# FFN input scaled and split by halves of the tokens instead of halves of the channels; GpSimd's bias and value passes begin when a whole chunk is normalized

## The chip, the cores and the metric

The kernel runs on one core of a Trainium2 chip. The core has five engines with a queue of instructions each: TensorE (PE, with its weight loads shown apart as PEld), VectorE (DVE), ScalarE (ACT), GpSimd (POOL) and SyncE (SP, which here only issues DMAs). Engines wait for each other through semaphores. The metric is the time of one execution on the device, in microseconds (us).

## The reference

Two sequences of 1024 tokens with 512 channels pass four residual layers, each behind a layer norm without weights:

```
x = x + attn_a(layernorm(x))     # 4 heads, sigmoid scores, causal
x = x + ffn(layernorm(x))        # f = 0
x = x + attn_b(layernorm(x))     # 32 heads, softmax with linear position bias, one shared key/value head
x = x + ffn(layernorm(x))        # f = 1, the same weights
# ffn(h):
routing   = softmax(h @ gate_w.T)             # 8 experts
in_scale  = routing @ in_channel_scale        # tokens x 512
out_scale = routing @ out_channel_scale       # tokens x 512
ffn       = (h * in_scale) @ sign(weight).T * out_scale + bias
```

All of it is float32. The FFN product is made in two parts for precision: the scaled input is split into a rounded part `h_hi` and the remainder `h_lo`, and both are multiplied with the sign matrix and summed.

## The kernel before

The kernel works on one sequence `b` (0, then 1) after the other. A tile `t` is 128 tokens, a chunk `c` is four tiles (512 tokens), so a sequence has two chunks. A layer norm is named by `l`: 0 before attention a, 1 before FFN f = 0, 2 before attention b, 3 before FFN f = 1.

The order of the work is written out by hand in `plan()` as one list of events. Each engine walks this list and emits its own part, so the list fixes the order on every queue. A "unit" is an event for which PE fills a PSUM buffer (three double banks `pair0` to `pair2` in rotation, and one single bank); ACT or DVE then empties it. PE fills the next unit on a buffer only when the one before on it was taken.

A chunk's norm: DVE makes the statistics, GpSimd the reciprocal root (L662), DVE four passes of one tile each (L1116), `xn = (x - mean) * rstd`. For l = 1 and 3 GpSimd adds the FFN's bias to the residual `x`, a tile at a time, as soon as that tile is normalized (L668); for l = 0 it makes attention a's values `va` in the same way (L676). GpSimd's other work is in the same queue: the causal masks of attention a (L687), and at the start the padding of the key weights (L653). PE turns `xn` around by transposes (L906), ACT copies the result to `xnT` (L764).

An FFN chunk, from there: PE makes the router's logits (L924), ACT and DVE the softmax, PE transposes the routing (L930), ACT copies it to `rT` (L779). Two "ins" units follow, `kp` = 0 and 1, each for two of the four blocks of 128 channels and all 512 tokens: PE makes `in_scale` by two products (L937), DVE multiplies it with the normalized input into `hf` (L1196), ACT rounds that into `h_hi` (L786), DVE subtracts for `h_lo` (L1200). Then come four "out" units, one a tile: PE makes `out_scale` (L943), then eight products with the sign matrix (L946), four with `h_hi` and four with `h_lo`. The first out unit of a chunk waits at L942 until both remainders are there. ACT and DVE finish a tile (L791, L1207, L1210: times `out_scale`, plus the biased `x`).

What `plan()` puts between ins and out units differs. For f = 0 other PE work stands between them: in chunk 0 the weighted sums of attention a (L856) and scores (L915), in chunk 1 the query products of attention b (L954). For f = 1, chunk 0, the units lie one by one between the groups of attention b's softmax. For f = 1, chunk 1, scores of the next sequence stand between them in b = 0 (L915) and nothing in b = 1, where this is the end of the program. So there are eight FFN chunks, named (b, f, c) below.

At the end of a sequence, finished tiles are stored, and the next sequence's tiles are loaded to the same place.

## Time and profile before

| | |
|---|---|
| three runs | 1105.69, 1111.13, 1111.61 us (median 1111.13) |
| profiled execution | 1109.19 us, of which the span from first to last instruction is 1107.5 us |
| PE busy | 927.9 us (84%) |
| DVE busy | 623.0 us (56%) |
| ACT busy | 453.8 us (41%) |
| POOL busy | 122.1 us (11%) |
| mean granted clock of PE | 0.92 of full speed |

Busy shares are means over stages that differ. Attention b's softmax takes the larger part of each sequence (roughly 200 to 500 us and 740 to 1055 us of the span); norms, attention a and the FFN chunks lie before and after it, and in each of these stages another engine is waited for. A row of the timeline gives start, length, engine, line, operation, tiles and shapes, the count of merged instructions, and in brackets how long the engine had been idle and who ended that. The chain of waits is followed back from the last instruction, at each step to what released it.

### The profile page before, as it was taken

The numbers are of one execution on the slowest core, as the hardware profiler recorded it, in microseconds if no ns is written. First come the engines' busy times: TensorE is split into PE (matmuls) and PEld (weight loads), VectorE is DVE, ScalarE is ACT, GpSimd is POOL, SyncE is SP. The second block draws the span as 40 slices with busy tenths as digits, with TensorE's granted clock in tenths as the row PEclk, the third lists the DMA queues.
The fourth block names the chain that finished last, engine by engine and source line by source line (L and its number), as shares of the span: only waits on it lengthen the run. The fifth ranks groups of instructions, "written<-read, shape, count | busy, mean of one in ns | idle before, by whom it ended". The sixth has DMA issues, their size and how long they took to land.

```text
span 1107.5 us, 13987 instructions
## 1 busy us (share of the span) xinstructions
PE 927.9 (84%) x5631; PEld 497.8 (45%) x5631; DVE 623.0 (56%) x885; ACT 453.8 (41%) x548; POOL 122.1 (11%) x165
## 2 busy tenths in 40 slices
PE   3899988788988888897859997887988888879965
PEld 2675744443333333443636674534433333334443
DVE  5443534775877768533344243638766885883223
ACT  1334222053464564666313322212445455556711
POOL 4530301100000000201404102020000000010020
PEclk9899989789999999898887897897999999999976
DMA  8000006250040000001020000453101300000101
GB/s 235 1 1 1 1 8 107 40 79 2 1 76 4 1 3 1 2 22 56 1 76 1 1 1 0 67 87 54 28 2 29 50 2 2 1 2 1 38 0 38
DMA packets 36730, 31.02 MB, mean 28 GB/s; under 512 B 9765, under 2 KB 31281, under 8 KB 36602
## 3 DMA queue, kind: packets, MB, share of 16 engines
q1 hardware_dynamic: 30464, 25.71, 12.2%
q10 hardware_dynamic: 6202, 4.42, 1.5%
q8 instruction: 45, 0.74, 0.3%
q14 instruction: 19, 0.16, 0.0%
HBM read 8.61 MB, written 4.19 MB: 12 GB/s over the span
## 4 chain that ended last, share of the span: by engine, by line
PE 61%; DVE 13%; issue 12%; ACT 10%; POOL 2%; ACTq 1%; DMA 1%; DVEq 0%; POOLq 0%
PE aux L870 12%; PE pair L1012 9%; ACT pb L823 7%; PE pair L915 6%; PE aux L1038 5%; PE pair L946 5%; PE aux L856 4%; PE pair L979 4%; DVE nmx L1237 3%; PE pair L954 3%; PE pair L924 2%; DVE xn L1116 2%; DVE st L1147 2%; DVE mx L1237 2%; PE aux L1028 2%
## 5 line engine op out<-in xcount | busy, mean ns | idle before, releaser
L823 ACT ACTIVATE pb<-pair 128x1024 f32<-128x1024 f32 x288 | 287.2, 1026 | 254.2 <-PE pair L1012 157.3
L1237 DVE TENSOR_REDUCE mx<-pair 128x2 f32<-128x1024 f32 (+3 forms) x216 | 243.9, 1180 | 43.8 <-PE pair L979 32.9
L1012 PE MATMUL pair<-qs,kst_all 64*128 64x512 f32 x576 | 138.0, 498 | 32.6 <-ACT pb L823 32.0
L870 PE MATMUL aux<-pb,vb 128*32 128x512 f32 x1152 | 157.1, 617 | 0.1
L979 PE MATMUL pair<-kst_all,qs 64*128 64x512 f32 (+3 forms) x768 | 145.5, 426 | 7.5 <-DVE nmx L1237 3.5
L1012 PEld LDWEIGHTS pair<-qs,kst_all 64*128 64x128 f32 x576 | 53.0, 191 | 138.0 <-ACT pb L823 70.0
L662 POOL TENSOR_TENSOR rstd<-ve,neghalf 128x4 f32<-128x4 f32 x16 | 16.2, 1015 | 766.2 <-DVE ve L1109 766.2
L1237 DVE TENSOR_REDUCE nmx<-pair 128x2 f32<-128x768 f32 (+3 forms) x88 | 93.7, 1121 | 11.8 <-PE pair L990 11.5
L979 PEld LDWEIGHTS pair<-kst_all,qs 64*128 64x128 f32 x768 | 72.6, 201 | 40.2 <-DVE mx L1237 20.0
L915 PE MATMUL pair<-work,xnT 128*128 128x512 f32 (+1 forms) x192 | 78.5, 556 | 3.7 <-DVE work L1155 3.4
L906 PE MATMUL pair<-ident,xn 128*128 128x128 f32 x256 | 43.1, 325 | 37.2 <-DVE xn L1116 37.2
L856 PE MATMUL aux<-work 128*128 128x128 f32 x576 | 69.1, 281 | 5.2 <-issue 5.2
L946 PE MATMUL pair<-wT,h_split 128*128 128x512 f32 x256 | 73.1, 431 | 0.0
L954 PE MATMUL pair<-xnT,wqkv 128*128 128x512 f32 x128 | 66.7, 681 | 4.9 <-ACT xnT L764 4.9
L856 PEld LDWEIGHTS aux<-work 128*128 128x128 f32 x576 | 67.7, 197 | 6.7 <-issue 6.5
L1116 DVE TENSOR_SCALAR xn<-x,mv,rstd 128x512 f32<-128x512 f32 x64 | 51.7, 870 | 20.4 <-POOL rstd L662 20.4
L1038 PE MATMUL aux<-wo,xnT 128*128 128x512 f32 x128 | 60.8, 619 | 1.8 <-ACT xnT L811 1.8
L764 ACT ACTIVATE xnT<-pair 128x1024 f32<-128x1024 f32 x28 | 28.4, 1025 | 80.3 <-PE pair L906 80.3
L946 PEld LDWEIGHTS pair<-wT,h_split 128*128 128x128 f32 x256 | 49.0, 202 | 17.5 <-issue 8.2
L915 PEld LDWEIGHTS pair<-work,xnT 128*128 128x128 f32 x192 | 39.8, 217 | 37.2 <-issue 29.4
L906 PEld LDWEIGHTS pair<-ident,xn 128*128 128x128 f32 x256 | 35.5, 169 | 46.8 <-issue 31.1
L986 PE MATMUL pair<-after_q,place 64*128 64x128 bf16 (+2 forms) x352 | 48.4, 271 | 0.0
(142 smaller groups left out, 920.5 us busy)
## 6 DMA issues: line engine op xcount, KB each, us to landing
qs<-qT_hi SPq DMA_DIRECT2D x128, 64.0 KB, 2.4
x<-in_L_attn_a_x_dram SPq DMA_DIRECT2D x8, 512.0 KB, 3.7
qs<-narrow SPq DMA_DIRECT2D x32, 128.0 KB, 4.3
out_dram<-x SPq DMA_DIRECT2D x8, 512.0 KB, 2.8
qs<-q_early SPq DMA_DIRECT2D x32, 64.0 KB, 2.4
qs<-h_split SPq DMA_DIRECT2D x32, 64.0 KB, 2.4
signs<-in_L_ffn_weight_dram ACTq DMA_DIRECT2D x1, 1024.0 KB, 7.4
wqkv<-in_L_attn_b_Wqkv_dram ACTq DMA_DIRECT2D x8, 128.0 KB, 5.3
```

The lines of the kernel that those rows point to most:

```text
L823: eng.activation(pb[:, n % NPB, :, :], bank[:, :, :], ACT.Exp).then_inc(act_took, 1)
L856: mm = eng.matmul(aux[n % 2][:, lo:lo + P], aw[m % 2][:, i, lo:lo + P], va[:, i, h * P:(h + 1) * P], start=(i == 0), stop=(i == t))
L870: mm = eng.matmul(aux[0][j * QR:(j + 1) * QR, :], vb[:, kt, :], pb[:, exp_index[u["k"]] % NPB, i, :], start=(kt == 0), stop=(kt == qt), ti ...
L906: mm = eng.transpose(bank[:, kt // 2, at:at + P], xn[:, t, kt * P:(kt + 1) * P], ident[:, :])
L915: mm = eng.matmul(bank[:, i - i0, w:CH], xnT[:, h, i * P:(i + 1) * P], qT[:, h, c * CH + w:(c + 1) * CH], start=True, stop=True)
L946: mm = eng.matmul(bank[:, 0, :], h[:, kt, t % TPC * P:(t % TPC + 1) * P], wT[:, kt, :], start=(m == 0), stop=(m == len(parts) - 1))
L954: mm = eng.matmul(bank[:, 0, :], wqkv[:, kt, k * P:(k + 1) * P], xnT[:, kt, c * CH:(c + 1) * CH], start=(kt == 0), stop=(kt == KT - 1))
L979: mm = eng.matmul(bank[:, i, a * w:(a + 1) * w], qs[mine, qt // 2 % NQS, g + a, qt % 2 * P:(qt % 2 + 1) * P], kst[qt // 2][mine, c * CH:c ...
L1012: mm = eng.matmul(bank[:, i, :], kst[qt // 2][mine, kt * P:(kt + 1) * P], qs[mine, qt // 2 % NQS, g:g + GQ, qt % 2 * P:(qt % 2 + 1) * P], ...
L1038: mm = eng.matmul(bank[:, 0, :], attT[:, kt * P:(kt + 1) * P], wo[:, kt, :], start=(kt == 0), stop=(kt == KT - 1))
L1116: eng.tensor_scalar(xn[:, t, :], x[:, t, :], mv[:, t, 0:1], rstd[:, t:t + 1], ALU.subtract, ALU.mult).then_inc(xn_ready, 1)
L1237: eng.tensor_reduce(o, bank[:, :, 0:n * w].rearrange("p j (a w) -> p j a w", a=n), AX.X, ALU.max, negate=True).then_inc(dve_took, 1)
```

## The change

Three things are changed. First, an ins unit is now a half of the tokens (`th` = 0 and 1, two tiles each) with all four blocks of channels, instead of a half of the channels with all tokens. PE makes it with four products of 256 columns instead of two of 512. Second, DVE multiplies for both halves first and subtracts for both afterwards, and the out units wait by halves: `out_scale` (the product of L943) waits for nothing of the split any more, the four products with `h_hi` wait for the half's rounding, the four with `h_lo` for its subtraction. Third, GpSimd's bias and value passes of a chunk begin when all four tiles of it are normalized.

```diff
-        in_xn = xn[:, TPC:2 * TPC, :].rearrange("p (a b) n -> p a b n", a=2)
-        hf = [in_xn, area(2 * NQS_WORDS + TPC * CH, 2, 2, CH)]
+        hf = [xn[:, TPC:2 * TPC, :], area(2 * NQS_WORDS + TPC * CH, KT, CH)]
...
# GpSimd, after_norm
-                for t in range(TPC):
-                    tile = TPC * c + t
-                    if l in (1, 3):
-                        eng.wait_ge(bias_copied, 1)
-                        eng.wait_ge(xn_ready, normed(b, l, tile))
+                if l in (1, 3):
+                    eng.wait_ge(bias_copied, 1)
+
+                    eng.wait_ge(xn_ready, normed(b, l, TPC * c + TPC - 1))
+                    for tile in range(TPC * c, TPC * (c + 1)):
                         eng.tensor_tensor(x[:, tile, :], x[:, tile, :], bias_bc[:, :], ALU.add).then_inc(biased, 1)
# GpSimd, stage_a_values
+                eng.wait_ge(xn_ready, normed(b, 0, TPC * c + TPC - 1))
                 for t in range(TPC * c, TPC * (c + 1)):
-                    eng.wait_ge(xn_ready, normed(b, 0, t))
                     eng.tensor_tensor(va[:, t, :], xn[:, t, :], vbc[:, :], ALU.mult).then_inc(va_ready, 1)
# ScalarE, ins
-                    eng.activation(h_hi[:, 2 * kp:2 * kp + 2, :], hf[c][:, kp, :, :], ACT.Copy).then_inc(hi_ready, 1)
+                    eng.activation(h_hi[:, :, mine], hf[c][:, :, mine], ACT.Copy).then_inc(hi_ready, 1)
# TensorE, ins
-                    for i in range(2):
-                        k = 2 * kp + i
-                        mm = eng.matmul(bank[:, i, :], scales[:, 0, k * P:(k + 1) * P], rT[:, c * CH:(c + 1) * CH],
-                                        start=True, stop=True)
+                    lo = c * CH + th * CH // 2
+                    for k in range(KT):
+                        at = k % 2 * CH // 2
+                        mm = eng.matmul(bank[:, k // 2, at:at + CH // 2], scales[:, 0, k * P:(k + 1) * P],
+                                        rT[:, lo:lo + CH // 2], start=True, stop=True)
# TensorE, out
-                    if t % TPC == 0:
-                        eng.wait_ge(lo_ready, 2 * ffn_index(b, f, t // TPC) + 2)
                     eng.matmul(bank[:, 1, :], rT[:, t * P:(t + 1) * P], scales[:, 1, :], start=True, stop=True)
-                    parts = [(h, kt) for h in (h_hi, h_lo) for kt in range(KT)]
...
+                    split = 2 * ffn_index(b, f, t // TPC) + t % TPC // 2 + 1
+                    for h, ready in ((h_hi, hi_ready), (h_lo, lo_ready)):
+                        if t % 2 == 0:
+                            eng.wait_ge(ready, split)
+                        for kt in range(KT):
+                            mm = eng.matmul(bank[:, 0, :], h[:, kt, t % TPC * P:(t % TPC + 1) * P], wT[:, kt, :],
+                                            start=(h is h_hi and kt == 0), stop=(h is h_lo and kt == KT - 1))
# VectorE, ins
-                    eng.tensor_tensor(hf[c][:, kp, :, :], bank[:, :, :],
-                                      norm_T(2 * f + 1, c)[:, 2 * kp:2 * kp + 2, :], ALU.mult).then_inc(dve_took, 1)
-
-                    eng.wait_ge(hi_ready, 2 * ffn_index(b, f, c) + kp + 1)
-                    eng.tensor_tensor(h_lo[:, 2 * kp:2 * kp + 2, :], hf[c][:, kp, :, :],
-                                      h_hi[:, 2 * kp:2 * kp + 2, :].bitcast(F32), ALU.subtract).then_inc(lo_ready, 1)
+                    mine = slice(th * CH // 2, (th + 1) * CH // 2)
+                    eng.tensor_tensor(hf[c][:, :, mine], bank[:, :, :].rearrange("p a (b q) -> p (a b) q", b=2),
+                                      norm_T(2 * f + 1, c)[:, :, mine], ALU.mult).then_inc(dve_took, 1)
+                    if th == 1:
+
+                        for th in range(2):
+                            mine = slice(th * CH // 2, (th + 1) * CH // 2)
+                            eng.wait_ge(hi_ready, 2 * ffn_index(b, f, c) + th + 1)
+                            eng.tensor_tensor(h_lo[:, :, mine], hf[c][:, :, mine], h_hi[:, :, mine].bitcast(F32),
+                                              ALU.subtract).then_inc(lo_ready, 1)
```

On DVE, in the last FFN chunk (1, 1, 1), `hf` lies in `work`, `h_hi` and `h_lo` both in `h_split`. Before:

```order
L1137 COPY rstk<-rt_hi 128x8x8 [waits rt_split]
L1138 TENSOR_TENSOR rstk<-rt,rt_hi 128x8x8
L1196 TENSOR_TENSOR work<-pair1,xnT 128x1024 [waits filled]
L1200 TENSOR_TENSOR h_split<-work,h_split 128x1024 [waits hi_ready]
L1196 TENSOR_TENSOR work<-pair2,xnT 128x1024 [waits filled]
L1200 TENSOR_TENSOR h_split<-work,h_split 128x1024 [waits hi_ready]
L1207 TENSOR_TENSOR work<-pair0,work 128x512 [waits os_ready]
```

And in the changed kernel (whose lines are numbered a little higher):

```order
L1140 COPY rstk<-rt_hi 128x8x8 [waits rt_split]
L1141 TENSOR_TENSOR rstk<-rt,rt_hi 128x8x8
L1200 TENSOR_TENSOR work<-pair1,xnT 128x4x256 [waits filled]
L1200 TENSOR_TENSOR work<-pair2,xnT 128x4x256 [waits filled]
L1207 TENSOR_TENSOR h_split<-work,h_split 128x4x256 [waits hi_ready] x2
L1214 TENSOR_TENSOR work<-pair0,work 128x512 [waits os_ready]
```

The second multiplication moved ahead of the first subtraction; the number of instructions and their sizes are the same.

On PE, in the same chunk, before:

```order
L937 MATMUL pair1<-narrow 128x512 [waits act_took]
L937 MATMUL pair1<-narrow 128x512
L937 MATMUL pair2<-narrow 128x512 [waits dve_took]
L937 MATMUL pair2<-narrow 128x512
L943 MATMUL pair0<-narrow 128x512 [waits lo_ready,act_took]
L946 MATMUL pair0<-wT,h_split 128x512 x8
L943 MATMUL pair1<-narrow 128x512 [waits dve_took]
L946 MATMUL pair1<-wT,h_split 128x512 x8
```

And in the changed kernel:

```order
L939 MATMUL pair1<-narrow 128x256 [waits act_took]
L939 MATMUL pair1<-narrow 128x256 x3
L939 MATMUL pair2<-narrow 128x256 [waits dve_took]
L939 MATMUL pair2<-narrow 128x256 x3
L943 MATMUL pair0<-narrow 128x512 [waits act_took]
L949 MATMUL pair0<-wT,h_split 128x512 [waits hi_ready]
L949 MATMUL pair0<-wT,h_split 128x512 x3
L949 MATMUL pair0<-wT,h_split 128x512 [waits lo_ready]
L949 MATMUL pair0<-wT,h_split 128x512 x3
L943 MATMUL pair1<-narrow 128x512 [waits dve_took]
L949 MATMUL pair1<-wT,h_split 128x512 x8
```

The wait for `lo_ready` moved five products back, and a wait for `hi_ready` came in; the third out unit has the same two waits for the second half.

On GpSimd no instruction moves past another; in the queue's last norm chunk the one wait for `xn_ready` stands ahead of the first bias pass alone, and is for the fourth tile.

## Rows read from the trace of the kernel before

**Rows 1.** The page's chain that ended last, by engine, shares of the span

```profile
PE 61%; DVE 13%; issue 12%; ACT 10%; POOL 2%; ACTq 1%; DMA 1%; DVEq 0%; POOLq 0%
```

**Rows 2.** Who line 943's engine sat idle for: us in total, times

```profile
  DVE h_split L1200: 12.8, 4
```

**Rows 3.** The chain in order of time: start us, us, engine, tile, line

```profile
479.52 1.24 DVE xn L1196
480.78 1.06 ACT h_split L786
481.87 1.24 DVE h_split L1200
483.70 3.55 PE pair L946 x8
489.69 2.04 PE pair L946 x8
...
558.30 3.15 PE pair L946 x8
...
1082.92 1.24 DVE work L1196
...
1090.88 3.71 PE pair L946 x8
```

**Rows 4.** Timeline of PE, first out units of (0,0,1), (0,1,0), (1,1,1)

```profile
160.69 0.49 PE L943 MATMUL pair<-narrow 64*128 64x512 f32 x1
...
483.24 0.46 PE L943 MATMUL pair<-narrow 64*128 64x512 f32 x1 [2.11 <-DVE h_split L1200]
...
1090.12 0.76 PE L943 MATMUL pair<-narrow 64*128 64x512 f32 x1 [6.38 <-DVE h_split L1200]
```

**Rows 5.** Windows: length, busy us of PE, PEld, DVE, ACT, POOL, then PE's clock

```profile
483.80:487.20 3.40, 3.40 (x10) 2.16 (x10) 0.00 (x0) 0.00 (x0) 0.00 (x0) 0.51 0.00 0
```

**Rows 6.** Timeline of DVE and POOL: passes of the two alone and beside each other

```profile
124.26 1.91 DVE L1116 TENSOR_SCALAR xn<-x,mv,rstd 128x512 f32<-128x512 f32 x4 [1.14 <-POOL rstd L662]
...
522.91 4.96 POOL L676 TENSOR_TENSOR work<-xn,vbc 128x512 f32<-128x512 f32 x4 [9.60 <-PE aux L870]
...
535.08 3.83 DVE L1116 TENSOR_SCALAR xn<-x,mv,rstd 128x512 f32<-128x512 f32 x4 [1.23 <-POOL rstd L662]
535.77 5.50 POOL L668 TENSOR_TENSOR x<-x,bias_bc 128x512 f32<-128x512 f32 x4 [0.83 <-DVE xn L1116]
...
538.84 0.68 DVE L1163 TENSOR_TENSOR x<-aux,x 128x512 f32<-128x512 f32 x1
```

**Rows 7.** Timeline of PE: transposes that wait for the third and fourth tile

```profile
133.45 0.63 PE L906 MATMUL pair<-ident,xn 128*128 128x128 f32 x4 [0.58 <-DVE xn L1116]
134.77 0.66 PE L906 MATMUL pair<-ident,xn 128*128 128x128 f32 x4 [0.69 <-DVE xn L1116]
...
456.81 0.66 PE L906 MATMUL pair<-ident,xn 128*128 128x128 f32 x4 [0.60 <-DVE xn L1116]
...
537.65 0.63 PE L906 MATMUL pair<-ident,xn 128*128 128x128 f32 x4 [0.81 <-DVE xn L1116]
...
1068.73 1.09 PE L906 MATMUL pair<-ident,xn 128*128 128x128 f32 x4 [0.54 <-DVE xn L1116]
```

**Rows 8.** Timeline of the first 50 us, DVE, POOL and PE

```profile
17.39 3.82 DVE L1116 TENSOR_SCALAR xn<-x,mv,rstd 128x512 f32<-128x512 f32 x4 [1.14 <-POOL rstd L662]
...
23.48 1.67 DVE L1155 TENSOR_SCALAR work<-xnT,wqk 128x512 f32<-128x512 f32 x4 [2.27 <-ACT xnT L764]
...
41.41 2.00 POOL L687 TENSOR_SCALAR_AFFINE_SELECT work<-work 128x128 f32<-128x128 f32 x8
42.53 4.57 PE L856 MATMUL aux<-work 128*128 128x128 f32 x20 [5.22 <-issue]
```

**Rows 9.** Timeline of PE: matmuls with 8 and with 512 moving columns

```profile
77.09 3.71 PE L924 MATMUL pair<-gateT,work 128*128 128x8 f32 x32 [0.33 <-ACT work L764]
...
549.90 1.16 PE L937 MATMUL pair<-narrow 64*128 64x512 f32 x4 [0.77 <-ACT narrow L779]
```

More of the change, by code:

```diff
@@ L780, in _ @@
                 elif kind == "ins":
-                    b, f, c, kp = args
+                    b, f, c, th = args
+                    mine = slice(th * CH // 2, (th + 1) * CH // 2)
                     eng.wait_ge(*took_at(u))
-                    if c >= 1 and kp == 0:
+                    if c >= 1 and th == 0:
                         eng.wait_ge(filled, unit_of["out", b, f, TPC * c - 1]["k"] + 1)
-                    eng.activation(h_hi[:, 2 * kp:2 * kp + 2, :], hf[c][:, kp, :, :], ACT.Copy).then_inc(hi_ready, 1)
+                    eng.activation(h_hi[:, :, mine], hf[c][:, :, mine], ACT.Copy).then_inc(hi_ready, 1)
                 elif kind == "out":
@@ L931, in _ @@
                 elif kind == "ins":
-                    _, f, c, kp = args
-                    if kp == 0:
+                    _, f, c, th = args
+                    if th == 0:
                         eng.wait_ge(*took_at(unit_of["rT", b, f, c]))
-                    for i in range(2):
-                        k = 2 * kp + i
-                        mm = eng.matmul(bank[:, i, :], scales[:, 0, k * P:(k + 1) * P], rT[:, c * CH:(c + 1) * CH],
-                                        start=True, stop=True)
+                    lo = c * CH + th * CH // 2
[3 more added lines that the diff above has]
+                                        rT[:, lo:lo + CH // 2], start=True, stop=True)
                 elif kind == "out":
                     _, f, t = args
-                    if t % TPC == 0:
-                        eng.wait_ge(lo_ready, 2 * ffn_index(b, f, t // TPC) + 2)
                     eng.matmul(bank[:, 1, :], rT[:, t * P:(t + 1) * P], scales[:, 1, :], start=True, stop=True)
-                    parts = [(h, kt) for h in (h_hi, h_lo) for kt in range(KT)]
-                    for m, (h, kt) in enumerate(parts):
-                        mm = eng.matmul(bank[:, 0, :], h[:, kt, t % TPC * P:(t % TPC + 1) * P], wT[:, kt, :],
-                                        start=(m == 0), stop=(m == len(parts) - 1))
+                    split = 2 * ffn_index(b, f, t // TPC) + t % TPC // 2 + 1
[5 more added lines that the diff above has]
+                                            start=(h is h_hi and kt == 0), stop=(h is h_lo and kt == KT - 1))
                 elif kind == "q":
@@ L1190, in _ @@
                 elif kind == "ins":
-                    _, f, c, kp = args
-                    if f == 1 and c == 0 and kp == 0:
+                    _, f, c, th = args
+                    if f == 1 and c == 0 and th == 0:
                         for a in range(NT // 2):
                             eng.wait_ge(stack_moved[a], 16 * 28 * (b + 1))
-                    eng.tensor_tensor(hf[c][:, kp, :, :], bank[:, :, :],
-                                      norm_T(2 * f + 1, c)[:, 2 * kp:2 * kp + 2, :], ALU.mult).then_inc(dve_took, 1)
-                    eng.wait_ge(hi_ready, 2 * ffn_index(b, f, c) + kp + 1)
-                    eng.tensor_tensor(h_lo[:, 2 * kp:2 * kp + 2, :], hf[c][:, kp, :, :],
-                                      h_hi[:, 2 * kp:2 * kp + 2, :].bitcast(F32), ALU.subtract).then_inc(lo_ready, 1)
+                    mine = slice(th * CH // 2, (th + 1) * CH // 2)
[3 more added lines that the diff above has]
+                        for th in range(2):
+                            mine = slice(th * CH // 2, (th + 1) * CH // 2)
+                            eng.wait_ge(hi_ready, 2 * ffn_index(b, f, c) + th + 1)
+                            eng.tensor_tensor(h_lo[:, :, mine], hf[c][:, :, mine], h_hi[:, :, mine].bitcast(F32),
+                                              ALU.subtract).then_inc(lo_ready, 1)
                 elif kind == "out":
```

## The prediction

> **What bounds the kernel now.** I read the page's chain first, then the chain in order of time, then the waits of the lines that the change touches, then the timeline around each of those waits. The chain lies on PE for 61% of the span, on DVE for 13% and on ACT for 10% [rows 1]. So an edit to DVE, ACT or GpSimd pays only where PE stands still for it. The reader should look for two such standstills.
>
> The first is in front of the out units. PE sat idle before line 943 four times for a subtraction of DVE, 12.8 us together [rows 2]. There the chain shows a series that runs on one engine at a time: multiplication 1.24, rounding 1.06, subtraction 1.24 us [rows 3]. The four places are the FFN chunks (0,1,0), (1,1,0), (0,1,1) and (1,1,1). In the four chunks of f = 0 the first out unit has no idle time at all, for other PE work fills the gap; (0,0,1) stands for them, beside two that wait [rows 4].
>
> The second is in front of the transposes. Four normalizing passes take 1.91 us where GpSimd does nothing, and 3.83 us where it works on the same chunk: the first two keep their pace, the last two take nearly a microsecond longer each [rows 6]. PE waits for those two tiles [rows 7].
>
> Behind the first kind of standstill PE's clock is at the lower of its two levels: 0.51 of full speed behind the gap at 483, where the lower level is 1.2 of 2.4 GHz [rows 5]. Eight sign products take 3.55, 3.15 and 3.71 us there and 2.04 us at the upper level [rows 3].
>
> **The change part by part.**
>
> *Ins and out units.* Before, the series is multiply, round, subtract, twice over, and the first sign product waits for all six steps. Afterwards the second multiplication stands directly behind the first, beside the first rounding; the first subtraction follows it, beside the second rounding. PE needs two steps for its first four products and three DVE steps for the next four.
>
> Chunks (0,1,0) and (1,1,0): the two ins units are some 5 us apart, so the first half is rounded long before. After the second multiplication (479.52 to 480.76 [rows 3]) DVE now makes the first subtraction until about 482.0. PE is free at 481.13 (483.24 less its gap of 2.11 [rows 4]), makes `out_scale` (0.4 us) and four sign products (four times 0.23 us at the upper level), reaches the remainder at 482.5 and doesn't wait. The gap goes. The next eight products took 3.55 us instead of 2.04 [rows 3] because PE's clock was low behind that gap [rows 5]; with PE busy up to there I expect the upper level, 1.5 us. That is 3.6 us, and 3.5 in (1,1,0), whose gap and slow products are alike.
>
> Chunk (0,1,1): of the 12.8 us, 2.2 are left for it (12.8 - 2 x 2.1 - 6.4 [rows 2, 4]). The six steps last some 7.1 us from the first multiplication on, so PE, busy with scores, comes to its out unit 4.9 us after that start. The first subtraction now ends 3.6 us after it, the second 4.8, and PE waits no more. The slow products behind it cost another 1.5 us over two units (3.15 instead of 2.04 us for the first eight [rows 3], the rest on either side). 3.7 us.
>
> Chunk (1,1,1), the end of the program: from the start of the first multiplication at 1082.92 [rows 3], the second ends at 1085.3, the first rounding at 1085.2, the first subtraction at 1086.4. The clock was low here and I leave it so, and four sign products last 1.85 us (half of 3.71 [rows 3]), from 1085.3 to 1087.15 with `h_hi`, to 1089.0 with `h_lo`. Before, the eighth ended at 1094.6. That is 5.6 us; the second unit may still run at the low level for a part, where before it ran at the upper, so I take 5.0.
>
> Sum: 15.8 us. Bounds: gaps alone without the clock, 2.1 + 2.1 + 2.2 + 3.8 = 10.2; 17 with everything.
>
> The products of 256 columns are not in the trace. Four of 512 took 1.16 us; products with 8 columns, where the weights alone set the pace, come every 0.116 us [rows 9]. Four of 256 cost between 4 x 0.116 = 0.46 us, what two of 512 cost, and 0.9 us if columns and weights add up. I take 0.05 us at each exposed chunk, 0.2 together (0 to 2). DVE's and ACT's instructions keep their number and size. In the f = 0 chunks the shorter series is hidden by the same PE work as before: nothing, and nothing is lost while that work is longer than the series.
>
> *Bias and value passes later.* Eleven of the sixteen norm chunks have a GpSimd pass beside them. In each the third and fourth pass get 0.96 us shorter ((3.83 - 1.91)/2 [rows 6]). It counts where PE waited: 0.58 + 0.69 us in the second norm of sequence 0 (134 us) and as much in that of sequence 1, 0.60 at 456.81, 0.81 + 0.69 at 537 and as much at 995, 0.54 + 0.24 at 1068 [rows 7]. Together 6.9 us (bounds 5 and 11: at most 1.9 us at each of the six). The other norms lie beside PE work or, at the start, behind a table load of ACT: nothing.
>
> The passes begin 1.2 us later, but without DVE they take 4.96 instead of 5.50 us [rows 6], so they end 0.8 us later. Nobody waits for a bias so soon. Queued behind them on GpSimd are masks and the next root. And DVE's next instructions can now meet them. Line 1163, which reads PSUM, keeps its 0.68 us beside a GpSimd pass [rows 6]. The scaling of attention a's queries doesn't have that: it is the same kind of instruction as a normalizing pass, and in the first chunk it starts at 23.48 us [rows 8]. The value passes now run until 24.4 there: the normalizing passes begin at 17.39 [rows 8] and take 1.91, a start of 0.15 and 4.96 follow [rows 6]. A held DVE pass ends some 0.3 us after the GpSimd pass that held it (538.9 against two passes from 535.77 [rows 6]), so the first query pass ends at 24.7 instead of 24.0, and PE's scores wait for it: 0.7 us lost. A chunk later GpSimd is itself late: value passes end some 1.5 us later, and behind them stand the padding copies, which meet DVE's casts, and the masks at 41.41, for which PE waits 5.22 us before 42.53 [rows 8]. I take 1.5 us for this place, the 0.7 within it; bounds 0.7 and 4 (the padding wholly behind DVE's casts and a longer stretch at the low clock). In the norm at 580 us the same collision may eat the 0.2 us won there or cost 0.7: I take 0.
>
> The Trainium skill says in "SBUF — State Buffer", section "Who interferes with whom", that such a DVE instruction and a GpSimd one hold one pair of ports in turn, for the whole instruction. By this, four GpSimd passes with two DVE passes between them would take 4.96 + 2 x 0.46, about 5.9 us. The trace has 5.50 [rows 6], so the lock isn't quite as strict here. By the rule the first query pass would end at 24.9 instead of 24.7, and the sum would be 0.2 us less.
>
> *Sum.* -15.8 - 6.9 + 1.5 + 0.2 = -21.0 us. The profiled execution took 1109.19 us (span 1107.5 and 1.7 around it), so 1088.2. Its time lies 1.9 us under the median of the runs, 1111.13, and within their spread of 6 us; I predict 1088.
>
> **The rivals.**
>
> *The waits go, the clock doesn't come back.* For it: the level before a stretch depends on what PE did, and the softmax around it moves too. Against it: PE would be busy without a gap at 481 to 483. Without the 4.5 us of clock in three chunks: 1092.7. Chance 0.15.
>
> *ACT takes over in the softmax tail.* Out units of (0,1,0) and (1,1,0) lie between exponentials; if ACT's exponentials set the pace there, PE's 7.1 us and the 2.1 us of norms at 456 and 995 come back as waits. Against it: the chain runs through PE's out products there [rows 3]. 1088.2 + 9.2 = 1097.4. Chance 0.07.
>
> *The change doesn't do what it says:* half of the out units' inputs come early, but the first product with `h_lo` still comes as late as before, as the first subtraction now stands behind the second multiplication. That is so if the ins units are so far apart that the second multiplication is late anyway. Then only norms gain, less the start: 1109.2 - 5.2 = 1104. The 1.24 us steps speak against it. Chance 0.05.
>
> *Slower: GpSimd's passes hold DVE.* Each of the 44 moved passes can hold one DVE pass for 0.96 us. If all hold one on the chain, that is 42 us against 22.7 us won: 1129. It decides from 24 held passes on. For it: the two query scalings and the casts at the start. Against it: behind most norms DVE next reads PSUM or waits for PE. Chance 0.03. The Trainium skill ("SBUF — State Buffer", "Who interferes with whom") names a DVE operation with two inputs in SBUF, as the subtractions are, as a further kind that meets GpSimd's reads. In this trace the bias passes are through several microseconds before a subtraction starts, so by that rule too nothing is added.
>
> **How the numbers follow.** Forecast 0.70 at 1088, own range 1082 to 1094 from the bounds of its terms. With the first two rivals and the runs' spread of 3 us to either side I take 1079 to 1099; outside are the last two and tails. About 0.5%, 5.5 us, is what a measurement can tell here. Faster 0.92 (forecast and the first two rivals), same 0.05 (the third, whose 5.2 us lie within the bound), slower 0.03.
>
> **What the new profile would show.** Right: no idle time of PE before the first out unit in (0,1,0), (1,1,0) and (0,1,1), and some 1.5 us in (1,1,1); eight products in about 2.1 us behind them; all normalizing passes at 0.54 us; GpSimd's passes at 1.27 us, starting behind the fourth; masks at about 43 us instead of 41.4. Wrong: an idle PE before the products with `h_lo`; ACT's idle time in the tail gone and PE waiting for exponentials; query passes of 1.5 us at more than two places; masks waited for at more than the start.

## The result, and the profile after

The changed kernel took 1080.49 us (median of four runs, 1075.98 to 1087.18) against 1109.61 for the kernel before: a ratio of 0.9742 with a 95% interval of 0.9708 to 0.9775. A second set of six runs gave 1078.16 and 0.9724 (0.9696 to 0.9751). It is 29 to 31 us faster; 21 were forecast. The first median lies within the range of 1079 to 1099, near its lower end, the second just under it; both are below the forecast's own range of 1082 to 1094. The profiled execution took 1075.98 us, its span 1074.2.

The chain of the page after, which answers to [rows 1]: DVE's share is down from 13 to 10%.

```profile
PE 64%; issue 11%; DVE 10%; ACT 10%; POOL 2%; ACTq 1%; DMA 1%; POOLq 0%; DVEq 0%
```

The four waits of [rows 2] are gone. Of the sign products (now line 949) the trace after says whom PE sat idle for, in us and times (one single wait, counted for the weight load with 1.63 and for the product with 1.12):

```profile
  ACT h_split L787: 2.8, 2
```

PE's timeline after, at the chunks (0,1,0), (0,1,1) and (1,1,1), with start, length, instruction and, in brackets, idle time before it. It answers to [rows 4]:

```profile
481.54 0.49 PE L943 MATMUL pair<-narrow 64*128 64x512 f32 x1
481.96 2.10 PE L949 MATMUL pair<-wT,h_split 128*128 128x512 f32 x8
...
544.28 1.19 PE L939 MATMUL pair<-narrow 64*128 64x256 f32 x8 [0.77 <-ACT narrow L779]
...
549.98 0.50 PE L943 MATMUL pair<-narrow 64*128 64x512 f32 x1
...
1054.92 0.62 PE L943 MATMUL pair<-narrow 64*128 64x512 f32 x1
1056.67 3.79 PE L949 MATMUL pair<-wT,h_split 128*128 128x512 f32 x8 [1.12 <-ACT h_split L787]
```

The gaps of 2.11 and 6.38 us before the out unit are gone, eight products take 2.10 us instead of some 3.5, and the last chunk alone still waits, 1.12 us for `h_hi`; its products still run at the low level, 3.79 us. Eight products of 256 columns take 1.19 us, as long as four of 512 [rows 9]. The windows behind, where [rows 5] had a clock of 0.51 (length, busy us of PE, PEld, DVE, ACT, POOL, then PE's clock):

```profile
481.90:485.30 3.40, 3.40 (x21) 2.07 (x24) 2.27 (x3) 3.40 (x5) 0.00 (x0) 1.00 0.00 0
550.00:553.40 3.40, 3.40 (x13) 2.25 (x13) 0.58 (x2) 1.46 (x5) 1.03 (x4) 1.00 0.00 0
```

The normalization at 532, after; it answers to [rows 6]. Four passes take 1.91 us instead of 3.83, and the bias passes behind them 4.96 instead of 5.50. All sixteen transposes run without a pause, where [rows 7] had 0.81 us:

```profile
532.46 1.91 DVE L1119 TENSOR_SCALAR xn<-x,mv,rstd 128x512 f32<-128x512 f32 x4 [1.23 <-POOL rstd L661]
...
533.15 1.97 PE L907 MATMUL pair<-ident,xn 128*128 128x128 f32 x16
...
534.51 4.96 POOL L667 TENSOR_TENSOR x<-x,bias_bc 128x512 f32<-128x512 f32 x4 [2.19 <-DVE xn L1119]
```

The start after, beside [rows 8]:

```profile
23.30 2.61 DVE L1158 TENSOR_SCALAR work<-xnT,wqk 128x512 f32<-128x512 f32 x4 [3.95 <-ACT xnT L764]
24.78 6.03 PE L916 MATMUL pair<-work,xnT 128*128 128x512 f32 x16 [3.40 <-DVE work L1158]
...
33.21 6.37 POOL L676 TENSOR_TENSOR work<-xn,vbc 128x512 f32<-128x512 f32 x4 [2.10 <-DVE xn L1119]
39.52 2.65 POOL L652 COPY wk<-wqkv 128x64 f32<-128x64 f32 x6
42.31 2.02 POOL L687 TENSOR_SCALAR_AFFINE_SELECT work<-work 128x128 f32<-128x128 f32 x8
43.44 2.90 PE L857 MATMUL aux<-work 128*128 128x128 f32 x12 [6.80 <-issue]
```

The four query passes take 2.61 us instead of 1.67, for the first is held by a value pass, and the masks start 0.9 us later than before. The second chunk's value passes take 6.37 us, the six copies behind them 2.65. Before, the value passes took 5.50, and the copies met DVE's casts:

```profile
37.00 4.27 POOL L653 COPY wk<-wqkv 128x64 f32<-128x64 f32 x6
```

Where the time came from, stage by stage. Each kernel has two profiles (the second ones are experiments 9 and 10 below). A stage runs from its first instruction to that of the next; an `ins` stage begins with DVE's first multiplication and ends at PE's second out unit, in (0,1,1) at the third. Times are in us, the difference is that of the means.

| stage | forecast | before | after | difference |
|---|---|---|---|---|
| start, to the first `ins` | +1.5 | 90.81, 89.58 | 91.73, 90.97 | +1.2 |
| `ins` and first `out` of (0,1,0) | -3.6 | 15.62, 15.63 | 11.93, 11.93 | -3.7 |
| the same, (0,1,1) | -3.7 | 13.61, 13.62 | 9.83, 9.83 | -3.8 |
| the same, (1,1,0) | -3.5 | 15.63, 15.63 | 11.94, 11.96 | -3.7 |
| (1,1,1), to the end | -5.0 | 24.55, 24.46 | 19.85, 19.81 | -4.7 |
| norm at 131 | -1.3 | 8.26, 8.53 | 8.42, 6.95 | -0.7 |
| norm at 453 | -0.6 | 10.26, 10.34 | 9.43, 9.40 | -0.9 |
| norm and router at 535 | -1.5 | 15.55, 15.55 | 12.56, 12.57 | -3.0 |
| norm at 581 | 0 | 6.09, 6.09 | 5.43, 5.43 | -0.7 |
| norm and router at 667 | -1.3 | 21.71, 21.71 | 16.60, 18.74 | -4.0 |
| norm at 992 | -1.5 | 10.23, 10.25 | 9.40, 9.40 | -0.8 |
| 1028 to the end of the norm at 1066 | -0.8 | 49.46, 49.43 | 43.97, 44.10 | -5.4 |
| all else | 0.2 | | | 0.1 |
| span | -21.0 | 1107.5, 1102.4 | 1074.2, 1075.6 | -30.1 |

The FFN terms are met to a few tenths. The rows of the norms brought 15.5 us instead of 6.9; 1.7 of it lies ahead of the last norm, where nothing is normalized (1028 to 1066: 37.80 us before, 36.05 after). "All else" hides changes that cancel: 587 to 627 got 1.3 us shorter by the means, the softmax of sequence 1 a microsecond longer.

### The profile page after: what moved, and what is told of

It reads as the page before. It is cut to its first block, busy times and chain, and to the rows that moved or that the text cites. A ratio compares the mean times of both kernels' runs of the same rounds, so it can differ in the third digit from the quotient of the medians.

```text
span 1074.2 us, 14019 instructions
## 1 busy us (share of the span) xinstructions
PE 910.3 (85%) x5663; PEld 492.4 (46%) x5663; DVE 605.3 (56%) x885; ACT 452.5 (42%) x548; POOL 118.6 (11%) x165
## 4 chain that ended last, share of the span: by engine, by line
PE 64%; issue 11%; DVE 10%; ACT 10%; POOL 2%; ACTq 1%; DMA 1%; POOLq 0%; DVEq 0%
PE aux L871 13%; PE pair L1015 10%; ACT pb L824 7%; PE pair L916 6%; PE aux L1041 5%; PE aux L857 5%; PE pair L949 5%; PE pair L982 4%; DVE nmx L1244 3%; PE pair L957 3%; PE pair L907 2%; PE pair L925 2%; PE aux L1031 2%; DVE mx L1244 2%; PE pair L1024 1%
## 5 line engine op out<-in xcount | busy, mean ns | idle before, releaser
L871 PE MATMUL aux<-pb,vb 128*32 128x512 f32 x1152 | 160.0, 627 | 0.1
L916 PE MATMUL pair<-work,xnT 128*128 128x512 f32 (+1 forms) x192 | 75.2, 537 | 5.6 <-DVE work L1158 5.3
L949 PE MATMUL pair<-wT,h_split 128*128 128x512 f32 x256 | 69.2, 414 | 1.1 <-ACT h_split L787 1.1
L957 PE MATMUL pair<-xnT,wqkv 128*128 128x512 f32 x128 | 63.5, 653 | 4.9 <-ACT xnT L764 4.9
L907 PE MATMUL pair<-ident,xn 128*128 128x128 f32 x256 | 38.5, 315 | 29.5 <-DVE xn L1119 29.5
L1150 DVE BATCH_NORM_STATS2 st<-x 128x6 f32<-128x512 f32 x64 | 40.0, 678 | 9.1 <-DMA x<-in_L_attn_a_x_dram 9.0
```

The costliest lines, as they stand in the source:

```text
L871: mm = eng.matmul(aux[0][j * QR:(j + 1) * QR, :], vb[:, kt, :], pb[:, exp_index[u["k"]] % NPB, i, :], start=(kt == 0), stop=(kt == qt), ti ...
L907: mm = eng.transpose(bank[:, kt // 2, at:at + P], xn[:, t, kt * P:(kt + 1) * P], ident[:, :])
L916: mm = eng.matmul(bank[:, i - i0, w:CH], xnT[:, h, i * P:(i + 1) * P], qT[:, h, c * CH + w:(c + 1) * CH], start=True, stop=True)
L949: mm = eng.matmul(bank[:, 0, :], h[:, kt, t % TPC * P:(t % TPC + 1) * P], wT[:, kt, :], start=(h is h_hi and kt == 0), stop=(h is h_lo and ...
L957: mm = eng.matmul(bank[:, 0, :], wqkv[:, kt, k * P:(k + 1) * P], xnT[:, kt, c * CH:(c + 1) * CH], start=(kt == 0), stop=(kt == KT - 1))
```

## The experiments

In all twelve, times are medians, and a ratio is to runs of the kernel before that were taken beside them. A gain in us is worked out from the ratio. Windows and rows are of one profiled execution each.

**1. pool_only: the GpSimd part alone, in the kernel before.**

```diff
-                        eng.wait_ge(xn_ready, normed(b, l, tile))
+                    eng.wait_ge(xn_ready, normed(b, l, TPC * c + TPC - 1))
...
-                    eng.wait_ge(xn_ready, normed(b, 0, t))
+                eng.wait_ge(xn_ready, normed(b, 0, TPC * c + TPC - 1))
```

> The kernel before with the third part of the change alone: GpSimd's bias and value passes begin when the chunk's four tiles are normalized. Theory A (the passes only take away PE's waits for the third and fourth tile): about 5 us faster (6.9 less 1.5 lost at the start), ins and out stages as before, masks of the first sequence near 42.4 us instead of 41.4. Theory B (the passes that move later come to hold DVE or PE elsewhere): no gain or slower, with a wait of PE for masks or for a held query pass of 1 us or more in each of the chunks.

1098.16 us, ratio 0.9916 (0.9887 to 0.9945): 9.3 us faster, where the forecast's terms make 5.4. Windows of the kernel before at the norms of 535, 667 and 1066:

```profile
535.08:550.63 15.55, 13.28 (x70) 10.51 (x70) 5.88 (x13) 6.97 (x10) 7.56 (x12) 0.78 0.00 0
667.44:689.15 21.71, 16.12 (x66) 10.14 (x65) 6.57 (x14) 5.35 (x7) 5.49 (x4) 0.75 0.00 0
1066.17:1077.83 11.66, 10.15 (x48) 9.31 (x48) 3.83 (x4) 2.05 (x2) 5.50 (x4) 0.56 0.00 1
```

The same stages of pool_only:

```profile
534.98:547.54 12.56, 11.49 (x70) 9.19 (x70) 3.97 (x14) 6.86 (x10) 6.99 (x12) 0.86 0.01 1
664.10:682.83 18.73, 14.07 (x66) 9.18 (x65) 4.66 (x15) 5.24 (x7) 4.94 (x4) 0.80 0.00 0
1057.35:1065.25 7.90, 7.17 (x48) 7.10 (x48) 1.92 (x5) 2.05 (x2) 4.94 (x4) 0.73 0.00 1
```

In the last one, 3.76 us shorter, PE's idle time fell from 1.51 to 0.73 only (length less PE's busy time); 2.98 us are the same 48 matmuls at a mean clock of 0.73 instead of 0.56. In the first, 1.2 of 3.0 us are idle time and 1.8 the clock.

**2. halves_only: the changed kernel without the GpSimd part** (its two waits as before, the diff above backwards).

> The kernel before with the halves of the tokens and the waits by halves, GpSimd's passes as before. Theory A (gain is the idle time before the out units and the low clock right behind it): about 16 us faster; PE's 12.8 us of idle time before line 943 are gone but for 1 to 2 us at the end. Theory B (the change of clock is wider than these places): clearly more than 16, 20 us or over, with stages between other places shorter at an unchanged idle time of PE.

1096.75 us, ratio 0.9893 (0.9846 to 0.994): 11.9 us, with an interval that holds both 7 and 17, so the 16 expected are neither confirmed nor refuted by the times. The profiled execution is the fastest of the four, 1090.93. The four FFN stages fall as in the full change (11.95, 9.84, 11.94, 19.84 us). The norms stay, but for one:

```profile
531.39:546.95 15.56, 13.29 (x73) 10.50 (x73) 5.87 (x14) 6.97 (x10) 7.54 (x12) 0.78 0.00 1
660.24:679.84 19.60, 14.00 (x69) 9.45 (x68) 6.57 (x15) 5.35 (x7) 5.50 (x4) 0.87 0.00 1
1052.59:1064.27 11.68, 10.32 (x48) 9.48 (x48) 3.84 (x5) 2.05 (x2) 5.50 (x4) 0.55 0.01 2
```

The stage at 667 lost 2.1 us of low clock although nothing in it was edited and its passes took as long as before. PE's idle time (span less its busy time, 179.5 us before) is 4.1 us less in pool_only and 13.8 less in halves_only, and no more than the sum of both less in the change: 15.7 and 12.6 in its two profiles.

**3. old_order: halves_only with DVE's order of before.**

```diff
-                    if th == 1:
...
-                        for th in range(2):
...
+                    eng.wait_ge(hi_ready, 2 * ffn_index(b, f, c) + th + 1)
+                    eng.tensor_tensor(h_lo[:, :, mine], hf[c][:, :, mine], h_hi[:, :, mine].bitcast(F32),
+                                      ALU.subtract).then_inc(lo_ready, 1)
```

> As the halves alone, but DVE keeps its old order, multiply, subtract, multiply, subtract, now by halves of the tokens; the waits are by halves. Theory A (PE only needs the first half early): as fast as the halves alone, about 16 us, since the second half is needed two out units later. Rival (DVE's two multiplications back to back are needed): 4 us or more slower than the halves alone, with PE idle before the third out unit of (0,1,1) and (1,1,1).

1095.49 us, ratio 0.9888 (0.9846 to 0.993), the same as halves_only, and the same FFN stages (11.93, 9.84, 11.93, 19.92). In the last chunk the first subtraction is again ahead of the second multiplication (DVE's timeline), and PE's only wait is the same 1.12 us:

```profile
1077.92 1.23 DVE L1202 TENSOR_TENSOR h_split<-work,h_split 128x1024 fp32r<-128x1024 f32 x1 [1.12 <-ACT h_split L786]
1079.06 1.22 DVE L1199 TENSOR_TENSOR work<-pair,xnT 128x1024 f32<-128x1024 f32 x1
```

```profile
1077.94 3.78 PE L948 MATMUL pair<-wT,h_split 128*128 128x512 f32 x8 [1.12 <-ACT h_split L786]
```

With the waits split, DVE's new order brings nothing.

**4. one_wait: halves_only, but the first out unit of a chunk waits for both remainders.**

```diff
+                    if t % TPC == 0:
+                        eng.wait_ge(lo_ready, 2 * ffn_index(b, f, t // TPC) + 2)
...
-                        if t % 2 == 0:
-                            eng.wait_ge(ready, split)
```

> As the halves alone, but the first out unit of a chunk waits for both halves' remainders at its head, as the kernel before did: only the order of DVE is new (multiply, multiply, subtract, subtract). Theory A (the finer waits make the gain in the softmax tail, the order of DVE the rest): no gain in chunks (0,1,0) and (1,1,0), about 3.7 us in (0,1,1) and 2.3 us in (1,1,1), 6 us in all. Rival (the order alone makes most of it): 12 us or more.

1104.55 us, ratio 0.9962 (0.9941 to 0.9983): 4.2 us. PE's rows of (0,1,0) and (1,1,1):

```profile
488.88 0.47 PE L944 MATMUL pair<-narrow 64*128 64x512 f32 x1 [2.12 <-DVE h_split L1206]
...
1087.82 0.76 PE L944 MATMUL pair<-narrow 64*128 64x512 f32 x1 [4.04 <-DVE h_split L1206]
```

Nothing is gained in (0,1,0) and (1,1,0) (15.62, 15.64 us), 3.7 in (0,1,1), 2.8 in the last. So the finer wait makes 3.7 us twice and 2 at the end. In (0,1,1), whose two `ins` units follow each other closely, the new order is enough by itself; there either edit does.

**5. fill_out: the kernel before, with thrown-away matmuls in PE's pauses before the out units.**

```diff
+                        if f == 1:
+                            for _ in range(27 if (b, t) == (1, TPC) else 8):
+                                eng.matmul(bank[:, 0, :], wT[:, 0, 0:P], wT[:, 1, :], start=True, stop=True)
                         eng.wait_ge(lo_ready, 2 * ffn_index(b, f, t // TPC) + 2)
```

> The kernel before, with nothing of the change in it. Ahead of the wait for both remainders of the second FFN of each sequence stand matmuls whose results are thrown away: 8 before the first output product of chunks (0,1,0), (0,1,1) and (1,1,0) (8 x 0.23 us = 1.8 of the pause of 2.11 to 2.18), 27 before that of chunk (1,1,1) (6.2 of 6.38). So the waits stay and only the pause on TensorE goes. Theory A (the low clock in the output products is what the pause leaves behind): the products of the first three chunks run at full clock, -1.5 us each, and those of the last one by up to -1.5: -4.5 to -6 us in all. Rival (the clock there falls for another reason, and the waits alone made the gain): 0 to +1 us.

1104.89 us, ratio 0.9939 (0.9913 to 0.9965): 6.8 us, with an interval of 3.9 to 9.7 that holds the 4.5 to 6 expected. PE's rows of (0,1,0) and (1,1,1); line 944 is the filler:

```profile
484.69 2.11 PE L944 MATMUL pair<-wT 128*128 128x512 f32 x8
486.78 0.49 PE L946 MATMUL pair<-narrow 64*128 64x512 f32 x1
487.20 2.10 PE L949 MATMUL pair<-wT,h_split 128*128 128x512 f32 x8
...
1074.77 7.92 PE L944 MATMUL pair<-wT 128*128 128x512 f32 x27
1082.62 0.50 PE L946 MATMUL pair<-narrow 64*128 64x512 f32 x1
1083.05 2.08 PE L949 MATMUL pair<-wT,h_split 128*128 128x512 f32 x8
```

The wait is as long as ever, the out unit starts no earlier, and yet the eight products behind it take 2.10 us: the first three out stages got 1.50, 1.51 and 1.52 us shorter. That is the clock term of the forecast, by itself (experiment 6 shows an exception). At the end 27 fillers ran partly at the low level and took 7.92 us, 1.4 longer than the wait; the products behind gave 2.1 back.

**6. fill_norm: the kernel before, with thrown-away transposes in the pauses between the turning transposes** (`filler` holds 1 to 7 for a tile).

```diff
+                        for _ in range(filler.get((b, l, t), 0)):
+                            eng.transpose(bank[:, 0, (t - t0) * P:(t - t0 + 1) * P], ident[:, :], ident[:, :])
                         eng.wait_ge(xn_ready, normed(b, l, t))
```

> The kernel before, with nothing of the change in it. Ahead of the waits of the turning transposes for the normalized tiles stand transposes whose results are thrown away, 1 to 7 each at 0.11 us, in the pauses of 0.24 to 0.81 us at 134, 456, 537, 670, 993 and 1068 us. The norm passes keep their time with GpSimd beside them. Theory A (the low-clock stretches that vanished around the normalizations at 537, 670 and 1066 us had been left by these pauses): TensorE's busy time at the low clock shrinks there by about 11 us, the time by 3 to 6 us. Rival (the low-clock stretches come and go by chance, or follow the longer pauses): no change within 2 us.

1104.56 us, ratio 0.9952 (0.9934 to 0.997): 5.3 us, the size of theory A, but not at its places:

```profile
541.45:556.77 15.32, 14.44 (x83) 11.44 (x83) 5.91 (x13) 6.97 (x10) 7.59 (x12) 0.78 0.00 1
667.97:689.68 21.71, 17.27 (x77) 11.54 (x76) 6.58 (x14) 5.35 (x7) 5.51 (x4) 0.74 0.00 1
1066.99:1075.53 8.54, 7.82 (x51) 7.60 (x51) 3.82 (x4) 2.05 (x2) 5.49 (x4) 0.74 0.01 3
```

At 541 and 668 the pauses are filled and the clock is as low as ever; at 1067 it is up from 0.56 to 0.74. But fill_out, which left the norms alone, shows the same at its own last norm, and at its norm of 538 a clock of 0.88 instead of 0.78:

```profile
537.86:551.96 14.10, 11.63 (x70) 9.07 (x70) 5.87 (x14) 6.72 (x10) 7.50 (x12) 0.88 0.00 0
1060.38:1068.94 8.56, 7.58 (x48) 6.82 (x48) 3.83 (x5) 2.05 (x2) 5.50 (x4) 0.73 0.01 3
```

There the pauses between the transposes are as long as in the kernel before:

```profile
540.42 0.63 PE L906 MATMUL pair<-ident,xn 128*128 128x128 f32 x4 [0.80 <-DVE xn L1119]
541.74 0.66 PE L906 MATMUL pair<-ident,xn 128*128 128x128 f32 x4 [0.69 <-DVE xn L1119]
```

So this low clock hangs on more than the pause beside it, and theory A falls as a statement on each pause. Its rival, chance, is not settled: two profiles of the kernel before agree here to 0.1 us, but two of the kernel after differ by 2.1 us at 667 (table).

The out units of fill_norm, which nobody edited, show the same. PE waits 2.18 us at (0,1,1) as before, and yet the eight products behind it run at the upper level; in (1,1,0) the low level lasts longer than before, and the stage takes 17.09 us instead of 15.63:

```profile
563.97 0.47 PE L947 MATMUL pair<-narrow 64*128 64x512 f32 x1 [2.18 <-DVE h_split L1204]
564.37 2.09 PE L950 MATMUL pair<-wT,h_split 128*128 128x512 f32 x8
...
1024.15 3.78 PE L950 MATMUL pair<-wT,h_split 128*128 128x512 f32 x8
```

PE's waits of 2.1 to 2.2 us before an out unit stand 14 times in the profiles of before, before_again, pool_only, fill_norm and one_wait. The eight products behind them took 2.57 to 3.78 us in 13 of them and 2.09 in this one.

**7 and 8. start_kept and pad_later: the changed kernel, with one edit each to its start.**

```diff
-                eng.wait_ge(xn_ready, normed(b, 0, TPC * c + TPC - 1))
                 for t in range(TPC * c, TPC * (c + 1)):
+                    eng.wait_ge(xn_ready, normed(b, 0, t if b == 0 else TPC * c + TPC - 1))
```

```diff
-                    if e[1:] == (0, 1):
-                        pad_weights()
...
                     mask(e[1])
+                    if e[1]["args"] == (0, HA - 1, TPC - 2):
+                        pad_weights()
```

> The changed kernel, but GpSimd's value passes of the first sequence begin tile by tile, as before. Theory A (the changed kernel lost 1.1 us at its start because these passes began later, and the eight masks with them): the masks stand at 41.4 us again and TensorE's wait for them ends near 42.5 instead of 43.4; 0.7 to 1.1 us faster than the changed kernel, less than its runs can tell, so it is read from the stage. Rival (the held query pass, which is gone in the changed kernel, takes it back): no change at the start.

> The changed kernel, but GpSimd's seven padding copies of the key weights (2.8 us at 39.5 to 42.3) are issued behind the eight masks for which TensorE waits until 43.4, not ahead of them. Theory A (the wait is GpSimd's queue): the masks begin near 39.6 and TensorE near 40.6, 2.8 us earlier, and the whole start with it: 2 to 3 us faster than the changed kernel. Rival (what follows, the normalization of the second chunk and its softmax, waits for something else that has the same end): 0 to 1 us.

start_kept: 1078.18 us, no difference that its runs can tell from the changed kernel; its start is 1.3 us shorter than in the first profile of that kernel and 0.5 than in the second. pad_later: 1073.37 us; its four runs lie from 1073.27 to 1075.03, three of them below all ten of the changed kernel; its start is 89.37 us against 91.73 and 90.97. Its GpSimd and PE rows beside those of the changed kernel:

```profile
32.16 6.38 POOL L676 TENSOR_TENSOR work<-xn,vbc 128x512 f32<-128x512 f32 x4 [2.09 <-DVE xn L1119]
38.50 3.47 POOL L687 TENSOR_SCALAR_AFFINE_SELECT work<-work 128x128 f32<-128x128 f32 x8
41.08 4.61 PE L857 MATMUL aux<-work 128*128 128x128 f32 x20 [5.50 <-issue]
```

The masks follow the value passes at once; PE starts 2.4 us earlier, at 41.08. Not all of that is the copies: the value passes already began 1.05 us earlier (32.16 against 33.21). Here GpSimd held the second query pass and not the first, so the scores began at 23.68 and not at 24.78. From the second chunk's norm to the first `ins` the start is 59.3 us, against 60.6 and 60.2 in the changed kernel: the copies are worth 1.0 to 1.3 us.

**9 and 10. after_again and before_again: both kernels once more, unedited.**

> The changed kernel once more, nothing edited, for a second profile. Its first one ran 12 us less at the low clock (in time) than the kernel before, of which the sum had counted about 4.5. Theory A (part of that is chance: low-clock stretches fall differently in each execution): the stages without an edit differ between the two profiles of this kernel by 2 to 5 us in sum, and its median stays within 1077 to 1084. Rival (all of it follows from the change): the two profiles agree stage by stage within 0.3 us.

> The kernel before once more, nothing edited, for a second profile. What recurs there is the part of the low clock that the change can have taken away: Theory A: low clock in the output products at 483, 558 and 1022 us (3.4 us busy each) and some 4 to 10 us of it in the stage at 1066 us stand there again; the stretches at 587 to 617 and at 667 to 690 us move. Rival: the whole table of before recurs within 0.3 us a stage.

1078.16 and 1109.95 us. Theory A holds for the kernel after: stages of its two profiles differ by up to 2.1 us, up and down (at 131 -1.5, at 654 +2.1, the softmax of sequence 1 -1.9). In the kernel before the low clock at 483, 558 and 1022 stands again, and so do the stages at 667 and 1066 to 0.1 us, the former against theory A; 587 to 627 moved, by 3.4 us, and the start by 1.2.

**11. both_start: the edits of 7 and 8 together.**

> The changed kernel with both edits of its start: value passes of the first sequence tile by tile, padding copies behind the masks. Alone they gave 1.3 and 2.4 us up to the first router scales (91 us). Theory A (both are work ahead of the same masks in one queue): the masks begin about 2.5 us before those of the changed kernel with the padding moved alone would, less what the value passes still take; the start is 3 to 4 us shorter, 1072 to 1077 us. Rival (one hides the other): no better than the padding copies alone, 2.4 us at the start.

1072.3 us (1071.79 to 1073.72), ratio 0.9673 (0.9646 to 0.9699), against 1078.16 for the changed kernel in the same job: the fastest version that is sure, 6 us better than the change. The start is 88.09 us, 3.6 and 2.9 shorter than in the two profiles of the change; where the rest of the 6 us comes from is not shown. GpSimd's and PE's rows:

```profile
31.00 5.50 POOL L676 TENSOR_TENSOR work<-xn,vbc 128x512 f32<-128x512 f32 x4 [0.73 <-DVE xn L1119]
36.46 4.93 POOL L687 TENSOR_SCALAR_AFFINE_SELECT work<-work 128x128 f32<-128x128 f32 x8
40.52 3.90 PE L857 MATMUL aux<-work 128*128 128x128 f32 x20 [4.44 <-issue]
```

**12. both_fill: both_start with fillers in the pauses that are left.**

```diff
+                        for _ in range({(1, 0, 0): 18, (1, 0, 4): 38, (1, 3, 4): 16}.get((b, l, t), 0)):
+                            eng.matmul(bank[:, 0, :], wT[:, 0, 0:P], wT[:, 1, :], start=True, stop=True)
                         eng.wait_ge(xn_ready, normed(b, l, t))
...
+                    for _ in range({(0, 0, 1): 14, (1, 0, 0): 8, (1, 0, 1): 14, (1, 1, 1): 8}.get((b, f, c), 0)):
+                        eng.matmul(bank[:, 0, :], wT[:, 0, 0:P], wT[:, 1, :], start=True, stop=True)
                     eng.wait_ge(soft_step, 6 * ffn_index(b, f, c) + 6)
```

> The kernel of the two edits at the start, and in it matmuls whose results are thrown away, in pauses of TensorE that the change left: 14, 8, 14 and 8 ahead of the router turns at 142, 605, 662 and 1048 us (pauses of 3.56, 2.07, 3.56 and 2.1 us), 18, 38 and 16 ahead of turns of normalized tiles at 502, 558 and 1037 us (4.89, 10.0 and 4.33 us). Theory A (a pause leaves low clock behind it, as the fillers before the output products showed at 1.5 us a pause): low-clock stretches of 6.8, 6.8, 13.7, 10.2 and 13.7 us behind these pauses shrink, 8 to 18 us faster than without the fillers. Rival (fillers run at the low clock themselves and delay what follows, as those before the last output products did by 1.4 us): within 4 us.

1071.96 us, but from 1064.41 to 1077.58: the median is that of both_start, and theory A's 8 us stand only in the fastest run, which is the profiled one. Its window from the first router of sequence 0's second chunk to the out units, and that of both_start:

```profile
133.94:152.17 18.23, 17.19 (x50) 8.76 (x49) 7.54 (x14) 5.41 (x7) 0.07 (x1) 0.91 0.00 0
```

```profile
136.45:158.31 21.86, 17.54 (x36) 7.87 (x37) 7.53 (x14) 5.41 (x7) 0.00 (x0) 0.76 0.00 0
```

In this execution the stage with one well-filled pause got 3.6 us shorter. The softmax of sequence 1 took 231.93 us there against 229.36. Of the other five runs two kept 2 and 4 us (1070.1 and 1068.18) and three nothing; why isn't known, for only one was profiled.

## Why the prediction was right, and where it was off

**Ins and out units, -15.8: right, place by place** (-15.9 in the table). Experiments 4 and 5 show its two halves apart: the wait, and 1.5 us of clock behind each of three waits. The 1.5 us are what these places cost in the kernel before, and no fixed price: in fill_norm one such wait left no low clock and one left more (experiment 6). Its last chunk behaved as told, with 1.12 us of PE's idle time where 1.5 were named. One reason was wrong: DVE's new order, on which the text built the chunks (0,1,0) and (1,1,0), is not what helps there; old_order gains as much. The split by tokens with its finer wait does it. For the narrower products the text took 0.46 us as the cost of two of 512 columns; [rows 9] make that 0.58. Eight of 256 columns cost what four of 512 did (1.19 and 1.16 us), so the 0.2 us named for them are not there.

**Bias and value passes, -6.9: the term that was mis-sized.** All normalizing passes became as short as said, and the pauses went. But the step priced the pauses alone ("It counts where PE waited"), and gave low clock to the FFN chunks only. The norms brought 15.5 us. pool_only, where nothing else is edited, shows that most of the difference is clock: 2.98 of 3.76 us in its last norm. Over the whole span, by the means of two profiles each, PE's idle time fell by 13.3 us (178.7 to 165.4) and its busy time, for the same work, by 16.8 (926.2 to 909.5). The sum had some 16.7 us of idle time (11.3 before the out units, 6.9 in the norms, 1.5 lost at the start) and 4.5 of clock. So the idle time came out somewhat smaller than forecast, and the clock nearly four times as large.

The clock of 0.56 at 1066 stood in the trace of before and was not priced. How much of it belongs to this edit is not settled. At 535 the 1.2 us of idle time need the shorter passes, but the clock does not: pool_only brought it to 0.86, fill_out with the passes of before to 0.88 (14.10 us), and halves_only and fill_norm left it at 0.78 (15.56 and 15.32). At 667 pool_only takes off 3 us, halves_only and fill_out 2.1 each. From 1028 on pool_only, fill_out and fill_norm all take off some 5, halves_only nothing.

Alone the two parts gave 9.3 and 11.9 us, 21 together, the change 29 to 31. The intervals of the parts, 6 to 13 and 7 to 17, are too wide to show that together they bring more than their sum: by the profiled executions, against the mean of before, the parts are 10.0 and 15.7 and the change 30.1. If something is left between them, it is low clock and not idle time, for the change's idle time fell by no more than its parts' together.

That the first median still fell into the wide range is in part luck: the range reached down to 1079 by the bounds of the terms and the spread of runs, and none of the rivals stood for more clock than was priced.

**Start, +1.5: right in size** (+1.2), but its second piece came about in another way. The held query pass let the first scores begin at 24.78, as told (24.7). The value passes had ended at 24.44 by the rows of the trace. The Trainium skill ("SBUF — State Buffer", "Who interferes with whom") has such a DVE pass wait for the whole GpSimd one; by an estimate from these rows it would end no sooner than 24.44 + 0.48 = 24.92. This case's trace has the scores begin before that. The second piece can be read from the second chunk's norm to the first `ins`: 59.93 to 59.96 us in all eight profiles in which this sequence's value passes begin tile by tile ahead of the copies, and 60.2 to 60.6 in after, after_again and pool_only. That is 0.3 to 0.7 us where 0.8 were told. There it was mainly the value passes that met DVE's casts (35.0 to 38.4 us), and the copies got shorter (4.27 to 2.65). The masks began at 42.3 and not at 43. Of PE's 6.80 us of wait there 5.22 are older than the change, and experiments 8 and 11 show that copies queued ahead of the masks are a part of them.

**The rivals.** The clock did come back (1.00 in the windows after, and experiment 5); no exponential became the bound, as the out units of (0,1,0) and (1,1,0) start without a wait; the first remainder is not late, in either order; GpSimd's moved passes held DVE at two places: a query pass at the start, and one at 577.26 (1.49 us instead of 0.48), where PE's wait for the first query pass grew by 0.15 us only (1.88 against 1.73). By the means no row of the table but the start got longer.

## What to carry to other kernels

A pause of TensorE can cost low clock behind it besides its own length: here 13 of 14 waits of some 2 us had slow products behind them. So read the granted clock of the stretch behind every pause that an edit shortens and write that price beside the pause's own. Give it a range that begins at nothing: an edit elsewhere moved these stretches too. Split a wait where the consumer needs its inputs in parts; the order of the producer matters only where its steps stand close together. And look at what is queued ahead of an instruction on the engine that the bound one waits for: seven small copies moved behind eight masks were worth 1.0 to 1.3 us, more than the 0.7 that a held DVE pass was priced at.

## What the runs showed of the hardware

The low clock need not stand beside the pause that it seems to follow: with the pauses at 541 and 668 filled, the clock stayed at 0.78 and 0.74, and in fill_out it rose at 1060 from 0.56 to 0.73 and at 538 from 0.78 to 0.88 with the norms untouched. Nor need a pause leave one: behind a wait of 2.18 us in fill_norm eight products ran at the upper level (2.09 us). Ten runs of the changed kernel, one program on one core, spread from 1074.65 to 1087.18 us, the mean granted clock from 0.939 to 0.923, by and large slower with the lower clock. Stages of its two profiles differ by up to 2.1 us, so a single profiled run tells what a stage's clock costs no better than that. And more work can cost no time: both_fill kept PE 15 us longer busy than both_start in its profiled run and took 8 us less, though the medians of the two are the same.
